# Edge attention, two expert layers and dense attention in one unrolled program

### What is the reference?

```python
x = x + gin(layernorm(x), adj)             # 128 graphs of 128 nodes, 128 features
# edge attention over 524288 random edges gives a gate per node, then 4 experts
h = (x_flat @ W_gat).reshape(M, HEADS, NUM_EXPERTS)          # M = 16384 nodes here
e = leaky_relu(a_src[src] + a_dst[dst], 0.2)
ee = exp(e - e_max[dst]); alpha = ee / (segment_sum(ee, dst)[dst] + 1e-16)
agg = segment_sum(h[src] * alpha[:, :, None], dst) + b_gat
scores = layernorm(agg).mean over heads; topk 2, softmax -> gates
out = sum_e gate_e * (gelu(x @ W1[e] + b1[e]) @ W2[e] + b2[e])   # 4 experts, hidden 256
x = x + that(layernorm(x))
# dense attention in each graph
h = xn @ W; s = h @ (a1 + a2)
att = softmax(where(adj > 0, leaky_relu(s)[:, :, None], NEG)); x = x + elu(att @ h)
# 8 experts, top 2 of softmax(xn @ gate_w + gate_b), hidden 256
x = x + moe(layernorm(x))
```

### What was edited?

The edge attention by blocks, both expert stages and the dense attention are merged into one function, `layers`, unrolled over 39 iterations. In iteration i TensorE, ScalarE and VectorE work on edge blocks 4i+2 to 4i+5, the four experts of group i-4, the dense attention of groups i-4 and i-5, and the eight experts of group i-6, as far as these exist. An iteration has four quarters, and an attention slot stands at the head of each quarter in TensorE's and in VectorE's program. The transposed one-hots now come from one comparison of a broadcast row of 1152 node numbers, loaded for each block, so that TensorE's transposes and ScalarE's copies of them are gone. Experts add straight into x. The gates are computed per group, or per four groups. The transposed x of the first layer goes through DRAM. What stays of the old function, up to the start of the blocks, is `edge_tables`.

```diff
@@ gin_layer
+            pool.sem_inc(xt_free, 1)
+            with pool.Fori(0, groups) as g:
+                pool.wait_ge(xt_ready, g + 1)
+                pool.dma_start(xt_all[bass.ds(g, 1), :, :].rearrange("o p c -> p (o c)"), flat(xt[:, :, :]))\
+                    .then_inc(xt_stored, 16)
+                pool.wait_ge(xt_stored, 16 * g + 16)
+                pool.sem_inc(xt_free, 1)
...
-                act.activation(flat(xt_keep[:, bass.ds(g * TB, TB), :]), b_xt[:, :], ACT.Copy).then_inc(xt_kept, 1)
@@ edge_attention: its loop over blocks is gone
-            with pe.Fori(0, rounds) as i:
-                for k in range(RING):
-                    b = RING * i + k
-                    pe.wait_ge(msg_ready, b + 1)
-                    scatter(k, b_s[k % 2], sum_done)
-                    pe.wait_ge(oh_ready, b + 2)
-                    turn_one_hots(k + 1, oh_turned)
-                    pe.wait_ge(oht_ready, b + 2)
-                    look_up(b + 1, (k + 1) % 2, b_d[(k + 1) % 2], look_done)
...
@@ layers, TensorE
+            def attend(b):
+                if has_block(b):
+                    pe.wait_ge(msg_ready, b + 1)
+                    for c in range(GC):
+                        mm = pe.matmul(b_att[b % 2][:, GC * LOOK:GC * LOOK + SUM], oh[:, b % 2, c, :],
...
+                    mm.then_inc(sum_done, 1)
+                if b >= 0 and has_block(b + 1):
+                    look_up(b + 1)
...
+            def up(u):
...
+                for c in range(HK):
+                    if place[u] > 0:
+
+                        last = units[place[u] - 1]
+                        pe.wait_ge(hid_ready[last[0]], HK * (nth(last) - 1) + c + 1)
+                    pe.matmul(b_z[c][:, :], w1[n][:, e, P * c:P * c + P], flat(xin[n][g % 2][:, :, :]),
+                              start=True, stop=True).then_inc(z_done[n], 1)
+
+            def down(u):
+                n, g, e = u
+                k = place[u] % 2
+                pe.wait_ge(hid_ready[n], HK * nth(u))
+                if place[u] > 1:
+                    last = units[place[u] - 2]
+                    pe.wait_ge(y_added[last[0]], nth(last))
...
+            for i in range(-1, LAST):
+                b, m, t, f = 4 * i + 2, i - 4, i - 5, i - 6
...
+                attend(b)
+                expert(0, m, 0)
+                apply_att(t)
+                expert(0, m, 1)
+                turn_gates(0, m)
+                expert(0, m, 2)
+                bias(0, m)
+
+                attend(b + 1)
+                expert(0, m, 3)
+                expert(1, f, 0)
+                expert(1, f, 1)
+                turn_gates(1, f)
+
+                attend(b + 2)
+                expert(1, f, 2)
+                turn_x2(t)
+                expert(1, f, 3)
+                logits(t)
+                expert(1, f, 4)
+                turn_x(m)
+                bias(1, f)
+
+                attend(b + 3)
+                expert(1, f, 5)
+                project(m)
+                expert(1, f, 6)
+                expert(1, f, 7)
+                turn_att(m)
@@ layers, VectorE
+            def hots(b):
+                one_hots(v, oh[:, b % 2, :, :], iota_b, low[:, b, :])
+                v.wait_ge(wide_in[b % 2], 16 * (b // 2) + 16)
+                v.tensor_scalar(oht[:, b % 2, :], wide[:, b % 2, :], node_no[:, b:b + 1], None, ALU.is_equal)\
+                    .then_inc(oh_ready, 1)
+
+            def attend(b):
+                if has_block(b):
+                    v.wait_ge(look_done, b + 1)
+                    v.wait_ge(gathered[b % RING], (16 * GC) * (b // RING + 1))
+                    messages(v, edge, b_att[b % 2][:, 0:GC * LOOK], got[:, b % RING, :, :], look, msg, left,
+                             parts[:, b % 2, :, :, :]).then_inc(msg_ready, 1)
+                if has_block(b - 1):
+                    v.wait_ge(sum_done, b)
+                    edge.mark(add_sum(v, edge, b_att[(b - 1) % 2][:, GC * LOOK:GC * LOOK + SUM], added,
+                                      acc[:, b - 1:b, :]))
+                if b >= 0 and has_block(b + 1):
+                    hots(b + 1)
...
+                attend(b)
+                expert(0, m, 0)
+                elu(t)
+                expert(0, m, 1)
+                choose(f)
+                expert(0, m, 2)
+
+                attend(b + 1)
+                expert(0, m, 3)
+                bias(0, m)
+                norm2(t)
+                expert(1, f, 0)
+                expert(1, f, 1)
+
+                attend(b + 2)
+                norm(m)
+                expert(1, f, 2)
+                shift(t)
+                expert(1, f, 3)
+                if quad:
+                    scores(i // QUAD)
+                expert(1, f, 4)
+
+                attend(b + 3)
+                expert(1, f, 5)
+                weigh(m)
+                expert(1, f, 6)
+                expert(1, f, 7)
+                bias(1, f)
+                if quad:
+                    two_best(i // QUAD)
```

More of the change, by code:

```diff
@@ L1027, in _ @@
                 act.wait_ge(more_turned, g + 1)
[L1028 to L1036, removed]
+                for q in range(3):
+                    ins = act.activation(oht[:, 4 * q:min(4 * q + 4, GC), :].rearrange("p c n -> p (c n)"),
+                                         b_t[q][:, 0:P * min(4, GC - 4 * q)], ACT.Copy)
+                ins.then_inc(more_oht, 1)
         @block.vector
@@ L1238, in dense_attention, with rank @@
-def dense_attention(nc, adj, w, keep):
-    x_keep, xt_keep, logits_keep = keep["x"], keep["xt"], keep["logits"]
-    tiles = x_keep.shape[1]
-    groups = tiles // TB
-    E = w["gate_w"].shape[1]
-    with Scope(nc, "gat") as s:
-        ident = s.sb("ident", [P, P])
-        adj_sb = s.sb("adj", [P, 2, TB, P])
+def rank(v, me, T, E, value, mask, beat, tie, out):
+    S = [P, T, E, E]
+    one, other = over(value.unsqueeze(3), S), over(value.unsqueeze(2), S)
+    beat = beat[:, 0:T * E * E].rearrange("p (t a b) -> p t a b", t=T, a=E)
+    tie = tie[:, 0:T * E * E].rearrange("p (t a b) -> p t a b", t=T, a=E)
+    lower, higher = (over(mask[:, k, 0:E, 0:E].unsqueeze(1), S) for k in range(2))
+    me.mark(v.tensor_tensor(beat, other, one, ALU.is_gt))
+    me.mark(v.tensor_tensor(tie, other, one, ALU.is_ge))
+    me.wait()
+    me.mark(v.tensor_tensor(beat, beat, higher, ALU.mult))
+    me.mark(v.tensor_tensor(tie, tie, lower, ALU.mult))
+    me.wait()
+    me.link(v.tensor_tensor(beat, beat, tie, ALU.add))
+    me.link(v.tensor_reduce(out, beat, AX.X, ALU.add))
@@ new lines, in layers, with nth @@
+def layers(nc, adj, sorted_dst, first, table, xt_all, w, keep, out):
+    x, idx, low, acc, far_parts = keep["x"], keep["idx"], keep["low"], keep["acc"], keep["far"]
+    tiles = x.shape[1]
+    groups = tiles // TB
+    n_edges = sorted_dst.shape[0] - GROUP
+    EXP = [a.shape[0] for a in w["W1"]]
+    H = w["W1"][0].shape[2]
+    HK = H // P
+    E0, E1 = EXP
+    N = TB * P
+    LOOK = PARTS * HEADS
+    SUM = PARTS * ROW
+    QUAD = 4
+    QT = QUAD * TB
+    LAST = groups + 6
+    units = []
+    for i in range(LAST):
+        units += [(0, i - 4, e) for e in range(E0) if 0 <= i - 4 < groups]
+        units += [(1, i - 6, e) for e in range(E1) if 0 <= i - 6 < groups]
+    place = {u: n for n, u in enumerate(units)}
+    def nth(u):
+        return u[1] * EXP[u[0]] + u[2] + 1
+    with Scope(nc, "lay") as s:
+        ident = s.sb("ident", [P, P])
+        iota_b = s.sb("iota_b", [P, P], BF16)
+        node_no = s.sb("node_no", [P, tiles])
+        mask = s.sb("mask", [P, 2, E1, E1])
+        wide = s.sb("wide", [P, 2, GROUP], U16)
+        got = s.sb("got", [P, RING, GC, TAB])
+        oh = s.sb("oh", [P, 2, GC, P], BF16)
+        oht = s.sb("oht", [P, 2, GROUP], BF16)
+        look = s.sb("look", [P, GC, HEADS])
+        msg = s.sb("msg", [P, GC, ROW])
+        left = s.sb("left", [P, GC, ROW])
+        parts = s.sb("parts", [P, 2, GC, PARTS, ROW], BF16)
+        added = s.sb("added", [P, ROW])
+        b_gat = s.sb("b_gat", [P, HC])
+        gamma = s.sb("gamma", [P, HC])
+        beta = s.sb("beta", [P, HC])
+        rden = s.sb("rden", [P, QT, HEADS])
+        agg = s.sb("agg", [P, QT, HC])
+        sqr = s.sb("sqr", [P, QT, HC])
+        small = s.sb("small", [P, QT])
+        small2 = s.sb("small2", [P, QT])
+        rs = s.sb("rs", [P, QT])
+        score = s.sb("score", [P, QT, E0])
+        beat = s.sb("beat", [P, QT * E0 * E0])
+        tie = s.sb("tie", [P, QT * E0 * E0])
+        ranks = s.sb("ranks", [P, QT, E0])
+        w1 = [s.sb(f"w1_{n}", [P, EXP[n], H]) for n in range(2)]
+        w2 = [s.sb(f"w2_{n}", [P, EXP[n] * HK, P]) for n in range(2)]
+        b1 = [s.sb(f"b1_{n}", [P, EXP[n] * HK]) for n in range(2)]
+        b2 = [s.sb(f"b2_{n}", [EXP[n], P]) for n in range(2)]
+        xin = [[s.sb(f"xin{n}_{k}", [P, TB, P]) for k in range(2)] for n in range(2)]
+        gates = [s.sb(f"gates{n}", [P, tiles, EXP[n]]) for n in range(2)]
```

(211 more changed lines are left out.)

783 lines of the change are left out of this document (314 added, 469 removed).

### Where does the old version spend its time?

The page is one execution under the profiler, slowest core; times in us unless marked ns, Lnnn a source line. Parts: engine busy times, 40 slices in busy tenths (PEclk is TensorE's granted clock), DMA queues, the critical chain, the costliest instruction groups (busy, mean ns, idle before and its releaser), DMA issues. The chain is left out here.

```text
span 6395.7 us, 61923 instructions
## 1 busy us (share of the span) xinstructions
PE 2817.0 (44%) x16169; PEld 2073.7 (32%) x16170; DVE 3345.4 (52%) x9671; ACT 1668.5 (26%) x2845; POOL 1125.7 (18%) x1228
## 2 busy tenths in 40 slices
PE   0011115455544511111111119993222222999999
PEld 0011113333333311111111117662222222777776
DVE  8999995555555543333333353334444445333333
ACT  0001103455555511111111104442111111444443
POOL 0000000000000047777777730000000000000000
PEclk9975556666666655555555559995555555999999
DMA  0000002111111121111111100000000000000000
GB/s 26 0 0 0 0 20 56 45 43 43 43 43 43 37 18 10 10 10 10 10 10 10 10 12 0 0 0 11 8 8 8 8 8 15 8 8 10 8 8 10
DMA packets 187010, 100.75 MB, mean 16 GB/s; under 512 B 81340, under 2 KB 169048, under 8 KB 186456
## 3 DMA queue, kind: packets, MB, share of 16 engines
q1 hardware_dynamic: 149816, 85.99, 5.1%
q0 software_dynamic: 37152, 14.34, 2.6%
HBM read 87.11 MB, written 13.11 MB: 16 GB/s over the span
## 5 line engine op out<-in xcount | busy, mean ns | idle before, releaser
L936 POOL DMA_INDIRECT att_got<-node_table,edge_idx x1152 | 1088.5, 945 | 357.9 <-issue 350.5
L1522 PEld LDWEIGHTS moe_b_y<-moe_w,moe_hid 128*128 128x128 f32 x6144 | 731.0, 192 | 130.2 <-issue 122.5
L1559 ACT ACTIVATE moe_hid<-moe_b_z,moe_b1c 128x512 f32<-128x512 f32 x768 | 527.6, 687 | 898.2 <-PE moe_b_z L1511 875.0
L1511 PE MATMUL moe_b_z<-keep_xt,moe_w 128*128 x1536 | 727.9, 596 | 75.1 <-DMA moe_b2r<-in_L_ffn_b 75.1
L1522 PE MATMUL moe_b_y<-moe_w,moe_hid 128*128 128x128 f32 x6144 | 744.2, 276 | 0.0
L1595 DVE SCALAR_TENSOR_TENSOR moe_acc<-moe_b_y,moe_gate,moe_acc 128x128 f32<-128x128 f32 x1280 | 360.5, 345 | 684.5 <-PE moe_b_y L1522 684.5
L1021 ACT ACTIVATE att_ones_of<-att_b_t 128x512 bf16<-128x512 f32 (+1 forms) x390 | 163.2, 491 | 1326.7 <-PE att_b_t L980 1326.7
L1094 DVE TENSOR_REDUCE att_look<-att_b_d 128x36 f32<-128x108 f32 x129 | 34.9, 271 | 845.1 <-DMA att_got<-node_table,edge_idx 837.0
L280 PE MATMUL sort_bank<-sort_ident,sort_keys 128*128 128x128 f32 x448 | 101.0, 418 | 810.5 <-DVE sort_keys L133 810.5
L973 PE MATMUL att_b_s<-att_parts,att_ones_of 128*128 128x60 bf16 x1161 | 81.5, 234 | 794.0 <-DVE att_parts L1104 794.0
L132 DVE TENSOR_TENSOR sort_keys<-sort_keys 128x1024 f32<-128x1024 f32 (+1 forms) x280 | 409.1, 1461 | 8.8
(11 more groups left out here) (314 smaller groups left out, 4516.4 us busy)
## 6 DMA issues: line engine op xcount, KB each, us to landing
gin_wide<-sorted_dst SPq DMA_DIRECT2D x128, 288.0 KB, 3.5
att_got<-node_table,edge_idx POOLq DMA_INDIRECT x1152, 2.4
gin_adj<-in_adj SPq DMA_DIRECT2D x32, 256.0 KB, 2.9
keep_x<-in_x SPq DMA_DIRECT2D x32, 256.0 KB, 3.2
gat_adj<-in_adj SPq DMA_DIRECT2D x32, 256.0 KB, 2.8
out<-keep_x SPq DMA_DIRECT2D x32, 256.0 KB, 2.3
sort_src<-in_L_ffn_edge_index SPq DMA_DIRECT2D x1, 2048.0 KB, 7.9
sort_dst<-in_L_ffn_edge_index SPq DMA_DIRECT2D x1, 2048.0 KB, 12.3
```

The costliest lines, as they stand in the source:

```text
L936: pool.indirect_dma_start(out=got[:, k, c, :], out_offset=None, in_=table, in_offset=bass.IndirectOffsetOnAxis(ap=which[:, c:c + 1].bitcas ...
L1511: pe.matmul(b_z[n % 4][:, :], w1[:, e, P * c:P * c + P], flat(xt_keep[:, bass.ds(g * TB, TB), :]), start=True, stop=True)\
L1522: mm = pe.matmul(b_y[e % 2][:, P * j:P * j + P], hid[e % 2][:, c, P * j:P * j + P], w2[:, e * HK + c, :], start=(c == 0), stop=(c == HK - 1))
L1559: act.activation(hid[e % 2][:, c, :], b_z[n % 4][:, :], ACT.Gelu, bias=b1c[:, n:n + 1]).then_inc(hid_ready, 1)
```

### How fast was the old version?

| quantity | value |
|---|---|
| median of 3 runs | 6400.84 us (6400.08 to 6406.98) |
| the profiled execution's own time | 6397.43 us |
| its span | 6395.7 us |
| TensorE matmul busy | 2817.0 us (44%) |
| VectorE busy | 3345.4 us (52%) |
| ScalarE busy | 1668.5 us (26%) |
| GpSimd busy | 1125.7 us (18%) |
| mean granted TensorE clock | 0.681 |

### What happened to the run time?

Change in run time: -19.3%.

The kernel takes 5166.05 us (median of 8 runs, 5161.96 to 5168.24) against 6401.55 us before (8 runs on the same chip): ratio 0.8068, 95% interval 0.8059 to 0.8077, 1235.5 us less. The prediction was 5400 us, range 5020 to 5850.

The account below looks back on a forecast made before the run. TensorE's work plus its waits for VectorE was taken to bound the merged iterations, with GpSimd hidden: 2310 us less about 10, plus 200, two iterations of 58, 25 of 96, five of 62, two of 34, about 5400 us, range 5020 to 5850.

Parts of the forecast that it names:

- The time ahead of the first expert: Start of the kernel: 2310 us of sort, first layer and tables, minus about 10, then 200 for 18 edge blocks.
- the 10 us expected from ScalarE's copy that is gone: First layer: about 10 us taken off the 2310 us because a copy is gone.
- A full iteration: Merged part: 57 us of TensorE work, 28 of waits, 8 and 3 lost, 96 us each, 25 iterations.
- The five iterations behind them: After the 25 full iterations: five without edge blocks, 62 us each.
- the rest of the sum: Partial iterations of the merged part: two of 58 us without the eight experts, and two of 34 us.
- TensorE's own work, 57 us with the look-ups: Full iteration: 48 us of experts, about 5 of dense attention at full clock, 4 of look-ups.
- 3 us lost on the dense chain: Full iteration: an estimated 3 us lost on the dense attention's chain between engines.
- The edge slots: Head of each quarter: TensorE waits about 7 us and loses 2 to the clock; 28 and 8 an iteration; look-ups 4.
- VectorE's scores of four groups: No own term; VectorE's 63 us a full iteration included some 8 of gates, not overlapping freely with TensorE.
- The order within a quarter: Head of each quarter: TensorE waits for VectorE's last expert additions, messages and next one-hots, about 7 us.
- The strongest way to the other side: Merged part: waits keep the clock at 0.50, a full iteration takes 145 us, kernel near 6850 us; given little weight.

### Why was the prediction right, and where its terms were off?

**The main cause of the outcome.** Two stages that left TensorE mostly idle were hidden between the experts' matmuls. These were the edge blocks, where TensorE was busy 19% of the time, and the dense attention, where it was busy 29%, both at half clock. With both overlaps taken out of the new program, and all its other rewriting left in, the kernel took 6408.0 us, as before the change. With only the dense attention spread between the experts it took 5510.5 us, and with both overlaps 5166.05 us. Of the 1242 us, 898 come with the overlap of the dense attention and a further 344 with that of the edge blocks; in the other order the edge blocks alone give 241 (6167.1 us) and the dense attention a further 1001. The prediction gave 5400 us and the right reason; the gain was 1235 us where 1000 were forecast.

**The time ahead of the first expert: right in size, a little short.** The prediction had about 2300 us to the first gather of the merged part and 200 us for the 18 blocks ahead of the first expert. Measured were 2332 us and 224 us. Before the change the first gather of the blocks started at 2315 us, so the merged part starts 17 us later, and the 10 us expected from ScalarE's copy that is gone did not come, less than 1 us of it at the first layer's last group: that group starts its copies at 2222.6 us after the change and at 2223.2 us before it.

**A full iteration: 96 us forecast, 85.5 measured.** This is the sum's main term (25 iterations in 2136.7 us, from one row maximum of the dense attention to the next): 25 times 10.5 us, and so 263 us too much. The five iterations behind them took 34 us less than forecast. Against these 297 us, the two terms above were 56 us short and the rest of the sum 13. That the total of 5395 us came out only 229 us too high is in part such cancelling. A full iteration's parts:

- *TensorE's own work, 57 us with the look-ups, and 3 us lost on the dense chain.* Iterations without edge blocks took 51.5 us for everything but the edges, where the prediction had 53 plus 3. With the chain's steps spread over the iteration nothing was lost on it: TensorE was busy 97.5% at full clock. The five iterations forecast without edge blocks, at 62 us each, took 276 us together, though the first of them still held two blocks and took 70.0.
- *The edge slots: 28 us of waits, 8 of lost clock, 4 of look-ups.* A slot is the place in each quarter where TensorE sums one edge block and looks up the next. This is the step that was mis-sized. Four slots cost 30.5 us together in an ordinary iteration (82.0 with edge blocks, 51.5 without), not 40. The waits were 21 us of these 30.5 (24 on the mean of all iterations: 4.4 us for messages and 1.6 us for one-hots in a slot), where 28 were forecast; clock, look-ups and sums had the other 9.5; the comparison that makes the transposed one-hots took 0.51 us where about 1 us was assumed. With TensorE's waits filled with matmuls the mean clock rose from 0.82 to 0.96 and the kernel took 5050.1 us, 1.1 us less for each of 105 slots after what those matmuls delay themselves, where the prediction charged 2 us to the clock.
- *VectorE's scores of four groups.* The prediction counted them as VectorE work behind TensorE's. They lengthen every fourth iteration by 10.2 us (92.2 against 82.0), and the next, which holds the choice of the two best experts, takes 3.2 longer, together 3.4 us on the mean. All of VectorE's work was forecast at 63 us an iteration; it was busy for 54.

On the comparison, the Trainium skill's page "VectorE: DVE Perf Modes", section "The perf-mode tier table (the rule you actually need)", lists tensor_scalar at 4x for bf16 in SBUF; here the input is uint16 and the output bf16, both 16-bit. With the fixed term of about 150 cycles and the 0.96 GHz that the section "The TRN2 errata — SBUF-src ops pay a fixed extra latency per instruction" of that page names, an estimate is (1152/4 + 150) / 0.96 = 456 ns. The trace has 516 ns in the median for 1152 columns, 13% more.

**The order within a quarter: the mechanism was right.** The prediction said that TensorE waits at the head of each quarter until VectorE has made the messages and the next one-hots. With nothing changed but TensorE's slot, put behind the second expert of each quarter, the kernel took 4513.1 us: 653 us less, an iteration of 60.6 us, the wait for messages gone from TensorE's list and the mean clock 0.97. At the head the two engines work in turn. So the measured kernel gains 1235 us by merging the stages and leaves 653 us in the place of TensorE's slot. The prediction priced the slot's waits and not another place for it. With the edge blocks ahead of the experts, where the slot's place changes nothing, the kernel took 5510.5 us; against that the overlap of the edge blocks is worth 344 us with the slot at the head and 997 with it moved.

**The strongest way to the other side did not come.** The prediction priced a clock of 0.50 throughout at 6850 us, with little weight. In the slots the clock fell to 0.50 and came back to 1.00 under the experts' matmuls; over full iterations it was 0.82. The prediction spoke of a clock between 0.50 and 0.85; the 0.85 was the mean of a window of 5 us that held both levels. How much such waits can do is shown by the program with the dense attention in one piece: mean clock 0.70, 116.2 us an iteration, 6167.1 us.

The Trainium skill's page "TensorE: Matmul & The Clock Gate", section "Part 1: The HAM clock gate (the "warmup" mystery)", gives two states of this clock, 1.2 and 2.4 GHz. The trace agrees: in windows of 1 us around a slot the granted clock read 1.00 before the fall and 0.50 for the 6 us behind it, and the experts' 128x512 matmuls took 592 ns at the least and in the median, and 1222 ns at the most.

### What carries over to other kernels?

Before merging stages, take from each the limit that binds it. Here a stage that was a chain between engines, 31 us a group with TensorE busy 29%, cost next to nothing once its steps lay between another stage's matmuls, and its overlap brought 898 us. The stage bound by GpSimd's gathers, about 1440 us long, brought 344 us with TensorE's slot at the head of each quarter (5510.5 to 5166.05 us) and 997 us with the slot moved (to 4513.1): the worth of an overlap depends on the waits that the shared iteration adds.

In a shared iteration a consumer's slot should not stand where its producer's stands, but later in its own engine's order. Here two experts later was enough, about 7 us for a producer that needs about 5 (VectorE's messages, sums and one-hots from 3606.5 to 3611.3 us); no other place was tried. After that look at the two busiest engines, here TensorE at 92% and VectorE at 89%, since with the same work no order takes an iteration below what the busier one needs.

### What did the runs show of the hardware that was not expected?

- Matmuls without use made the kernel faster: 18 of 128x128 in f32 in each slot's waits raised the mean granted clock from 0.82 to 0.96 over full iterations and took 116 us off 5166.
- VectorE's comparison of a uint16 row of 1152 columns with a column scalar into bf16 took 516 ns, and nine comparisons of 128 columns each in bf16 took 1.55 us in one slot. One instruction over nine times the columns took a third of the time of nine.
- The nine transposes and three ScalarE copies of a block that the comparison replaced are gone, and so are the experts' separate accumulators and copies of the gates. Together all this brought nothing where the stages stand one after the other: without the overlaps the new program took 6408.0 us, as the old one. It left out 64 us in which TensorE had waited for the gates ahead of the first expert, and lost as much in other places. What the new one-hots are worth between the experts no run shows.
